# One layer of retention and routed experts: x and the output moved in smaller pieces, VectorE's and TensorE's order changed in two places

## The chip, the cores and the metric

The kernel runs on the 8 cores of one Trainium2 chip. Each core takes two of the 16 batch items (512 tokens of 128 features) and runs the same program on its own data; no core talks to another. The metric is device time in microseconds (us) of one execution, that of the slowest core.

## The reference

`x` is normalised per token (`xn`), then two branches read `xn` and are added to `x`:

```python
xn = layernorm(x)                                   # (16, 256, 128)
# branch 1: retention, 16 heads of 8, decay gamma_h ** (i - j)
q, k, v = xn @ W_q.T, xn @ W_k.T, xn @ W_v.T
attn = einsum('bihd,bjhd->bhij', q, k) * decay / sqrt(8)
y = einsum('bhij,bjhd->bihd', attn, v)
y = group_norm_per_head(y) * gn_weight + gn_bias
a = y @ W_o.T
# branch 2: two rounds over the same 8 experts in 4 groups
z = xn
for _ in range(2):
    zn = rmsnorm(z) * norm_w
    combine = top2_groups_top1_expert(softmax routers of zn)
    h = silu(einsum('td,efd->tef', zn, w1))         # F = 256
    z = z + einsum('ted,te->td', einsum('tef,edf->ted', h, w2), combine)
out = x + a + z
```

All 8 experts are computed densely for every token and weighed by `combine`.

## The kernel before, in words

Tokens lie in four tiles of 128 (`TI`), two per item (`TB`), features on the other axis. Every engine has its own instruction list, written out by hand; tables such as `PE_AT` and `DVE_AT` say at which step (round, k) a piece of the retention branch is put between the experts. A round has 16 steps (8 experts, two halves of F each).

**Start.** SyncE's queue loads x in one transfer (L364), then the first weights `w1`, `w_proj`, more `w1`, the table `tail`, `w2` and `decay`; ScalarE's queue loads the table `head` (L709), which holds the identity, the router and a constant -0.5. VectorE's `layernorm` waits for x and then does, half by half, statistics (L735), aggregates (L738) and `ab` (L740). GpSimd raises `ab` to the power -0.5 (L1065). VectorE normalises tiles 0 and 1 into `zn` (L748), splits the first weights' low part (L754, after ScalarE's high part L624), and normalises tiles 2 and 3. TensorE, which until then multiplies zeros (L594), transposes `zn` (L392). ScalarE and VectorE copy the transposes out as a high and a low part, `zhi` (L631) and `zlo` (L759). The first two `up` products run in halves of the tokens (`half_up`, L440 to L446), all later ones whole (`expert_up`, L424 to L426).

**Steps.** At each step TensorE does an `up` of three products, ScalarE the hidden layer (`hidden`, L653); every other step has an expert's `down` (L452, L454), whose four tiles VectorE weighs and adds (L790, to `z` in round 0 and to `total` in round 1).

**Retention.** Queries and keys are projected at steps 2 and 3, keys times values (`ret_kv`, L509) at 4 and 5. VectorE's `ret_masked` at step 3 multiplies the queries by four masks (`qmask`, L890) and by the decay (`q1`, L893). `ret_k0` (L902) at steps 4 and 5 makes `k0` of item 0 and 1, after ScalarE's copies of v (`ret_v`, L677 and L678). TensorE's `ret_state` (L521, at steps 6 and 7) multiplies `k0` with v; VectorE sums and spreads the result into `state` (L918 to L926). `ret_score` (L538, at steps 8 and 12) needs `qmask`, the keys and all six `state`; VectorE multiplies scores by the decay into `A` (L934).

**Turn.** Between the rounds TensorE runs `ret_av` of an item, a pair of transposes of the new `zn`, then the other item and the other pair (L614 to L617). `ret_av` has three products of `state` with `q1` (L549) and 32 small ones of `A` with v (L554); the trace counts two passes for each. Pair 0 needs tiles 0 and 1 normalised by VectorE (L773), pair 1 tiles 2 and 3. VectorE's group statistics (L942) come after the second `zlo`.

**Round 1.** ScalarE's three router functions (L643 to L646) come after the hidden layer of step 2, the group mean (L682) after that of step 3.

**End.** The last weighings run in the order of `ENDING`: tiles 0 and 1 are complete first, then 2, then 3. SyncE waits for each half and stores it (L376, L377).

Of the kernel before, what the change touches and what calls it, by code (L numbers as in the profile page):

```python
# [24 lines left out]
P = 128  # L25
B, T, D = 16, 256, 128
# [53 lines left out]
    "tanh": ((0, 2), (1, 2)),  # L80
# [10 lines left out]
    "masked": (0, 3),  # L91
# [17 lines left out]
for _table, _items in ((HEAD, (("ident", P), ("minus_half", TI), ("earlier", NG * NG), ("wins_needed", NG),  # L109
                               ("router", NR), ("norm_w", 1), ("gn_w", 1), ("gn_b", 1))),  # L110
                       (TAIL, (("kdecay_tok", STATES * Q), ("qdecay", STATES * Q), ("headmask", P), ("headmean", P),
                               ("own", 2 * QP)))):
    _at = 0
    for _name, _w in _items:
        _table[_name] = (_at, _at + _w)
        _at += _w
# [13 lines left out]
def head_constants():  # L130
    import numpy as np

    return {
        "ident": np.eye(P),
        "minus_half": np.full((P, TI), -0.5),
        "earlier": np.tile((np.arange(NG)[:, None] > np.arange(NG)[None, :]).reshape(1, -1), (P, 1)),
        "wins_needed": np.tile(np.arange(NG)[None] - 1.0, (P, 1)),
    }
# [59 lines left out]
def program(nc, x, head, w_proj, w1, w2, tail, decay, out):  # L198
    with ExitStack() as ctx:
# [19 lines left out]
        half = head_of("minus_half")  # L219
# [67 lines left out]
        s_x = sem("s_x")  # L287
# [70 lines left out]
        @block.sync  # L358
        def _(sp):
            def load_weights(dst, src, g, done):  # L360
                sp.dma_start(dst[:, g * WG:(g + 1) * WG, :], src[g].rearrange("p (k n) -> p k n", k=WG))\
                    .then_inc(done[g], 16)

            sp.dma_start(xin[:].rearrange("p (b t) d -> p b (t d)", b=BC),  # L364
                         x.rearrange("(b p t) d -> p b (t d)", b=BC, t=TB)).then_inc(s_x, 16)
            load_weights(w1nat, w1, 0, s_w1)
            load_weights(w1nat, w1, 1, s_w1)
            sp.dma_start(wproj[:], w_proj.rearrange("p (m n) -> p m n", m=4)).then_inc(s_wproj, 16)
            load_weights(w1nat, w1, 2, s_w1)
            load_weights(w1nat, w1, 3, s_w1)  # L370
            sp.dma_start(tl[:], tail).then_inc(s_tail, 16)
            for g in range(NW):
                load_weights(w2nat, w2, g, s_w2)
            sp.dma_start(decay_sb[:], decay.rearrange("p (g n) -> p g n", g=QUARTERS)).then_inc(s_decay, 16)
            for n, _, tiles in halves():
                sp.wait_ge(s_acc, acc_of(1, LAST, tiles[-1]))  # L376
                sp.dma_start(out.rearrange("(b p t) d -> b p (t d)", b=BC, t=TB)[n],  # L377
                             total[:, tiles[0]:tiles[-1] + 1, :].rearrange("p t d -> p (t d)")).then_inc(s_out, 16)
            sp.wait_ge(s_out, 16 * BC)

        @block.tensor
        def _(pe):
# [158 lines left out]

            def ret_av(b):
                if b == 0:
                    pe.wait_ge(s_q1, BC)
                    pe.wait_ge(s_A, QUARTERS * BC * C // BURST)
                chunks = [yy[:, b * T + c * Q:b * T + (c + 1) * Q] for c in range(C)]

                for c in range(1, C):
                    pe.matmul(chunks[c], state[:, b, c - 1, :], q1[:, b, (c - 1) * Q:c * Q], start=(c == 1),  # L549
                              stop=False, skip_group_check=True)  # L550
                for c, o in enumerate(chunks):
# [48 lines left out]
            for r in range(ROUNDS):  # L600
# [12 lines left out]
                if r == 0:  # L613
                    ret_av(0)  # L614
                    norm_transpose(1, 0)
                    ret_av(1)
                    norm_transpose(1, 1)  # L617

        @block.scalar
        def _(act):  # L620
# [95 lines left out]
            for r in range(ROUNDS):  # L716
                for s in range(K):
                    hidden(r, s)
                    if r == 0 and s == 1:
                        ret_x()  # L720
                    others(r, s)
                if r == 0:
                    square_sum(0)
                    square_sum(1)
                    for n, cols, _ in halves():
                        norm_high(1, n, cols)

        @block.vector
        def _(dve):
            def layernorm():  # L730
                dve.wait_ge(s_x, 16)
                for n, _, tiles in halves():
                    both = slice(tiles[0], tiles[-1] + 1)
# [152 lines left out]
            def ret_masked():  # L886
                dve.wait_ge(s_queries, 1)
                dve.wait_ge(s_tail, 16)
                for n in range(2 * QP):
                    dve.tensor_scalar(qmask[:, n, :], qT[:], tail_of("own")[:, n:n + 1], None, ALU.mult)\  # L890
                        .then_inc(s_qmask, 1)
                for b in range(BC):
# [57 lines left out]
            def others(r, s):  # L950
# [15 lines left out]
                if (r, s) == DVE_AT["masked"]:  # L966
                    ret_masked()
# [39 lines left out]
        def _(pool):  # L1007
# [27 lines left out]
            def group_affine():  # L1035
# [3 lines left out]
                pool.wait_ge(s_gn_mean, 1)  # L1039
                pool.tensor_tensor(gv[:, 0], gmv[:, 0], gmv[:, 0], ALU.mult).then_inc(s_gn, 1)  # L1040
# [19 lines left out]

            pool.memset(k0[:].rearrange("p b c n s -> p (b c n s)"), 0.0).then_inc(s_zero_k, 1)
            pool.wait_ge(s_head, 16)
# [59 lines left out]
```

## Time and profile before

| | |
|---|---|
| median of 3 runs | 83.49 us (83.37 to 84.06) |
| the profiled execution | 83.87 us |
| span of its slowest core (core 7) | 82.1 us; the others 81.2 to 81.6 |
| TensorE products, busy | 75.9 us, 92% of the span |
| VectorE, ScalarE, GpSimd, busy | 50.9, 31.3, 9.2 us |
| DMA | 3.69 MB; HBM read 3.30 MB, written 0.26 MB |
| granted TensorE clock | full in all 40 slices |

The span runs from the first to the last instruction of the slowest core; some 1.8 us of the profiled execution lie around it. A chain of work is the sequence that ended last, followed back from the last instruction: each piece was released by the one before it or follows it on the same engine. "issue" is time in which the engine waited for nothing that the profile shows. In timelines a row merges neighbouring instructions of one line; durations of pipelined matmuls overlap, so the chain's shorter pieces are the ones to add up.

### The profile page before, as it was taken

The page shows a single profiled execution, that of the slowest core. Times are in us where ns is not written, and L with a number is a line of the kernel's source. Part 1 is how long each engine was busy: PE and PEld are TensorE (multiplying, and loading weights), DVE is VectorE, ACT ScalarE, POOL GpSimd, SP SyncE. Part 2 cuts the span into 40 slices and gives each one's busy share as a digit, 9 for nine tenths or more (in the row PEclk, how much of TensorE's full clock was granted, in tenths as well). Part 3 has the DMA queues.
Part 4 walks back from the last instruction along what each step waited for, and adds up shares of the span by engine and source line. Part 5 has one row for each costly group of instructions (what it writes and reads, how often), then busy time and mean ns, then how long its engine had stood idle before and what let it go on. Part 6 is the DMA issues. An engine that isn't in the chain of part 4 may idle for free.

```text
span 82.1 us, 2262 instructions; the slowest of 8 cores (81.2 to 82.1 us)
## 1 busy us (share of the span) xinstructions
PE 75.9 (92%) x752; PEld 66.6 (81%) x752; DVE 50.9 (62%) x188; ACT 31.3 (38%) x65; POOL 9.2 (11%) x25
## 2 busy tenths in 40 slices
PE   2996999999599999999999999999999999999970
PEld 2995778576499889979999998885999989999960
DVE  2739695779979669458837852567454450453770
ACT  3313564878705130522202232457763232520200
POOL 4006500000000000000000330324730000000000
PEclk9999999999999999999999999999999999999999
DMA  0699999100000000000000000000000000000011
GB/s 0 149 214 269 314 307 296 61 8 0 0 0 4 0 8 0 0 0 12 0 0 0 0 8 0 0 8 0 0 0 4 0 8 0 0 0 0 0 64 64
DMA packets 2298, 3.69 MB, mean 45 GB/s; under 512 B 240, under 2 KB 880, under 8 KB 2288
## 3 DMA queue, kind: packets, MB, share of 16 engines
q1 hardware_dynamic: 2144, 3.48, 14.5%
q10 hardware_dynamic: 144, 0.09, 0.7%
q8 instruction: 6, 0.10, 0.5%
q14 instruction: 4, 0.03, 0.2%
HBM read 3.30 MB, written 0.26 MB: 43 GB/s over the span
## 4 chain that ended last, share of the span: by engine, by line
PE 75%; DVE 11%; DMA 5%; issue 4%; DVEq 1%
PE down L452 15%; PE down L454 15%; PE up L424 8%; PE up L426 7%; PE up L425 6%; DMA xin<-x 5%; PE yy L554 3%; PE score L538 2%; PE up L446 2%; PE up L440 2%; PE up L452 2%; DVE qmask L890 2%; PE yy L549 2%; DVE total L790 1%; PE mix L409 1%
## 5 line engine op out<-in xcount | busy, mean ns | idle before, releaser
L653 ACT ACTIVATE hf<-up 128x512 f32<-128x512 f32 x32 | 18.9, 596 | 31.0 <-PE up L426 28.6
L452 PE MATMUL down<-w2nat,hf 128*128 128x128 f32 x112 | 21.7, 275 | 0.0
L454 PE MATMUL down<-w2nat,hf 128*128 128x128 f32 x112 | 21.7, 275 | 0.0
L452 PEld LDWEIGHTS down<-w2nat,hf 128*128 128x128 f32 x112 | 17.9, 191 | 1.1
L454 PEld LDWEIGHTS down<-w2nat,hf 128*128 128x128 f32 x112 | 17.0, 192 | 0.0
L790 DVE SCALAR_TENSOR_TENSOR total<-down,combine_tok,total 128x128 f32<-128x128 f32 x28 | 8.1, 344 | 10.5 <-PE down L454 9.1
L424 PE MATMUL up<-zhi,w1hi 128*128 128x512 f32 x28 | 13.7, 490 | 0.1
L790 DVE SCALAR_TENSOR_TENSOR z_more<-down,combine_tok,z_more 128x128 f32<-128x128 f32 x28 | 8.1, 344 | 4.9 <-PE down L454 4.8
L426 PE MATMUL up<-zlo,w1hi 128*128 128x512 f32 x28 | 11.1, 395 | 0.0
L425 PE MATMUL up<-zhi,w1lo 128*128 128x512 f32 x28 | 11.0, 393 | 0.0
L594 PE MATMUL up<-zeros 128*128 128x256 f32 x30 | 5.6, 367 | 1.6 <-DVE zeros L972 1.6
L424 PEld LDWEIGHTS up<-zhi,w1hi 128*128 128x128 f32 x28 | 5.3, 190 | 1.9 <-issue 1.5
L594 PEld LDWEIGHTS up<-zeros 128*128 128x128 f32 x30 | 5.4, 278 | 1.6 <-issue 1.6
L426 PEld LDWEIGHTS up<-zlo,w1hi 128*128 128x128 f32 x28 | 5.3, 188 | 1.2
L425 PEld LDWEIGHTS up<-zhi,w1lo 128*128 128x128 f32 x28 | 5.3, 190 | 0.7 <-issue 0.5
L1012 POOL TENSOR_TENSOR rstd<-ms,hd 128x2 f32<-128x2 f32 x2 | 1.5, 748 | 37.9 <-DVE squares_dve L767 37.9
L934 DVE TENSOR_TENSOR A<-score,decay_sb 128x512 f32<-128x512 f32 x4 | 2.6, 685 | 1.4 <-PE yy L538 1.4
L1065 POOL TENSOR_TENSOR scales<-ab,hd 128x2 f32<-128x2 f32 (+1 forms) x3 | 2.4, 822 | 5.0 <-DVE ab L740 4.8
L754 DVE TENSOR_TENSOR w1lo<-w1nat,w1hi 128x512 fp32r<-128x512 f32 (+1 forms) x5 | 2.8, 579 | 0.0
L624 ACT ACTIVATE w1hi<-w1nat 128x512 fp32r<-128x512 f32 x4 | 2.5, 628 | 0.6 <-DMA w1nat<-w 0.6
L446 PE MATMUL up<-zlo,w1hi 128*128 128x256 f32 x8 | 2.5, 310 | 0.2
L440 PE MATMUL up<-zhi,w1hi 128*128 128x256 f32 x8 | 2.5, 311 | 0.0
(153 smaller groups left out, 113.4 us busy)
## 6 DMA issues: line engine op xcount, KB each, us to landing
w1nat<-w SPq DMA_DIRECT2D x4, 256.0 KB, 6.5
w2nat<-w SPq DMA_DIRECT2D x4, 256.0 KB, 9.2
tl<-tail SPq DMA_DIRECT2D x1, 322.0 KB, 7.9
xin<-x SPq DMA_DIRECT2D x1, 256.0 KB, 4.2
wproj<-w_proj SPq DMA_DIRECT2D x1, 256.0 KB, 6.7
decay_sb<-decay SPq DMA_DIRECT2D x1, 256.0 KB, 9.2
out<-total SPq DMA_DIRECT2D x2, 128.0 KB, 1.7
hd<-head ACTq DMA_DIRECT2D x1, 83.5 KB, 4.1
```

The source lines that it names most:

```text
L424: pe.matmul(o, w1hi[:, k, :], zhi[:], start=True, stop=False)
L425: pe.matmul(o, w1lo[:, k, :], zhi[:], start=False, stop=False)
L426: pe.matmul(o, w1hi[:, k, :], zlo[:], start=False, stop=True).then_inc(s_up, 1)
L440: pe.matmul(o, w1hi[:, k, :], zhi[:, cols], start=True, stop=False, skip_group_check=True)
L446: mm = pe.matmul(o, w1hi[:, k, :], zlo[:, cols], start=False, stop=True, skip_group_check=True)
L452: pe.matmul(o[:, toks], hf[:, FC * e, toks], w2nat[:, FC * e, :], start=True, stop=False, skip_group_check=True)
L454: return pe.matmul(o[:, toks], hf[:, FC * e + 1, toks], w2nat[:, FC * e + 1, :], start=False, stop=True, skip_group_check=True)
L594: pe.matmul(up[0][:, 0:T], zeros[:, 0:P], zeros[:], start=True, stop=True)
L653: act.activation(hf[:, k, :], up[n % 2][:, :], ACT.Silu).then_inc(s_h, 1)
L754: dve.tensor_tensor(w1lo[:, cols, :], w1nat[:, cols, :], w1hi[:, cols, :].bitcast(F32), ALU.subtract)\
L790: dve.scalar_tensor_tensor(out=dst, in0=src, scalar=combine[:, e // PG, e % PG, t:t + 1], in1=dst, op0=ALU.mult, op1=ALU.add).then_inc(s_a ...
L934: dve.tensor_tensor(A[:, item, first:first + BURST, quarter, :], score_bank[quarter][:, 0:BURST * P].rearrange("p (c n) -> p c n", c=BURST ...
```

## The change

x is loaded by two transfers, one per item, each with its own semaphore, and VectorE waits for each half just before its statistics. The constant -0.5 leaves the head table and is written by GpSimd; `group_affine` takes over the wait for the table. `ret_masked` is cut in two: two masked queries at step 3, two at step 4, where `k0` of item 0 comes first; the decayed queries move to step 10. The products of `state` with `q1`, of both items, run ahead of the turn's first transposes, and the second transposes ahead of item 1's products of `A` with v. ScalarE's router functions of round 1 move behind the hidden layer of step 3. The output's tiles 2 and 3 are stored one by one, the last from ScalarE's queue.

```diff
 ACT_AT = {
-    "tanh": ((0, 2), (1, 2)),
+    "tanh": ((0, 2), (1, 3)),
 DVE_AT = {
-    "masked": (0, 3),
+    "masked": ((0, 3), (0, 4)),
+    "decayed": (0, 10),
...
-        half = head_of("minus_half")
+        half = sb("minus_half", [P, TI])
...
-            sp.dma_start(xin[:].rearrange("p (b t) d -> p b (t d)", b=BC),
-                         x.rearrange("(b p t) d -> p b (t d)", b=BC, t=TB)).then_inc(s_x, 16)
+            for n, _, tiles in halves():
+                sp.dma_start(xin[:, tiles[0]:tiles[-1] + 1, :].rearrange("p t d -> p (t d)"),
+                             x.rearrange("(b p t) d -> b p (t d)", b=BC, t=TB)[n]).then_inc(s_x[n], 16)
...
-            for n, _, tiles in halves():
-                sp.wait_ge(s_acc, acc_of(1, LAST, tiles[-1]))
-                sp.dma_start(out.rearrange("(b p t) d -> b p (t d)", b=BC, t=TB)[n],
-                             total[:, tiles[0]:tiles[-1] + 1, :].rearrange("p t d -> p (t d)")).then_inc(s_out, 16)
-            sp.wait_ge(s_out, 16 * BC)
+
+            sp.wait_ge(s_acc, acc_of(1, LAST, TB - 1))
+            sp.dma_start(out.rearrange("(b p t) d -> b p (t d)", b=BC, t=TB)[0],
+                         total[:, 0:TB, :].rearrange("p t d -> p (t d)")).then_inc(s_out, 16)
+            sp.wait_ge(s_acc, acc_of(1, LAST, TB))
+            sp.dma_start(out.rearrange("(b p t) d -> b t p d", b=BC, t=TB)[1, 0], total[:, TB, :]).then_inc(s_out, 16)
+            sp.wait_ge(s_out, 16 * (BC + 1))
...
+            def ret_earlier():
+                pe.wait_ge(s_q1, BC)
+                pe.wait_ge(s_A, QUARTERS * BC * C // BURST)
+                for b in range(BC):
+                    for c in range(1, C):
+                        pe.matmul(yy[:, b * T + c * Q:b * T + (c + 1) * Q], state[:, b, c - 1, :],
+                                  q1[:, b, (c - 1) * Q:c * Q], start=(b == 0 and c == 1), stop=False,
+                                  skip_group_check=True)
...
                 if r == 0:
+                    ret_earlier()
+                    norm_transpose(1, 0)
                     ret_av(0)
-                    norm_transpose(1, 0)
+                    norm_transpose(1, 1)
                     ret_av(1)
-                    norm_transpose(1, 1)
...
                         norm_high(1, n, cols)
+            act.wait_ge(s_acc, acc_of(1, LAST, TI - 1))
+            act.dma_start(out.rearrange("(b p t) d -> b t p d", b=BC, t=TB)[1, 1], total[:, TI - 1, :])\
+                .then_inc(s_out, 16)
...
             def layernorm():
-                dve.wait_ge(s_x, 16)
                 for n, _, tiles in halves():
+                    dve.wait_ge(s_x[n], 16)
...
-            def ret_masked():
-                dve.wait_ge(s_queries, 1)
-                dve.wait_ge(s_tail, 16)
-                for n in range(2 * QP):
+            def ret_masked(part):
+                if part == 0:
+                    dve.wait_ge(s_queries, 1)
+                    dve.wait_ge(s_tail, 16)
+                for n in range(QP * part, QP * (part + 1)):
                     dve.tensor_scalar(qmask[:, n, :], qT[:], tail_of("own")[:, n:n + 1], None, ALU.mult)
...
+            pool.memset(half[:], -0.5).then_inc(s_half, 1)
             pool.memset(k0[:].rearrange("p b c n s -> p (b c n s)"), 0.0).then_inc(s_zero_k, 1)
-            pool.wait_ge(s_head, 16)
+            pool.wait_ge(s_half, 1)
```

`ret_av` keeps only its products of `A` with v; `ret_decayed` holds the two products into `q1` that `ret_masked` had.

## Rows read from the trace of the kernel before

**Rows 1.** The page: its first line, and the chain's shares by engine.

```profile
span 82.1 us, 2262 instructions; the slowest of 8 cores (81.2 to 82.1 us)
...
PE 75%; DVE 11%; DMA 5%; issue 4%; DVEq 1%
```

**Rows 2.** Timeline of core 7: start us, length us, engine, line, operation, tiles.

```profile
1.54 0.93 SPq L361 DMA_DIRECT2D w1nat<-w  x2
...
5.36 0.49 DVE L735 BATCH_NORM_STATS2 stats<-xin 128x6 f32<-128x128 f32 x2 [1.72 <-DMA xin<-x]
...
6.32 0.48 DVE L735 BATCH_NORM_STATS2 stats<-xin 128x6 f32<-128x128 f32 x2
6.38 0.63 ACT L624 ACTIVATE w1hi<-w1nat 128x512 fp32r<-128x512 f32 x1 [0.64 <-DMA w1nat<-w]
...
7.37 0.60 DVE L748 TENSOR_SCALAR zn<-xin,mv,scales 128x128 f32<-128x128 f32 x2
...
7.87 0.56 PE L392 MATMUL mix<-hd,zn 128*128 128x128 f32 x2 [0.63 <-DVE zn L748]
...
8.38 0.60 DVE L748 TENSOR_SCALAR zn<-xin,mv,scales 128x128 f32<-128x128 f32 x2
...
9.38 0.35 PE L440 MATMUL up<-zhi,w1hi 128*128 128x256 f32 x1
```

**Rows 3.** Timeline of core 4, the same stretch.

```profile
6.77 0.63 ACT L624 ACTIVATE w1hi<-w1nat 128x512 fp32r<-128x512 f32 x1 [1.44 <-DMA w1nat<-w]
...
8.85 0.35 PE L440 MATMUL up<-zhi,w1hi 128*128 128x256 f32 x1
```

**Rows 4.** DMA issues of the page: KB each, median us from issue to landing.

```profile
wproj<-w_proj SPq DMA_DIRECT2D x1, 256.0 KB, 6.7
```

**Rows 5.** Chain of work from 17 to 30 us: start us, us, what.

```profile
18.58 0.75 DVE qmask L890 x2
...
21.70 0.85 PE yy L521 x6
...
25.09 0.61 PE mix L521 x6
...
28.24 0.26 PE score L538 x2
```

**Rows 6.** Timeline of core 7 from 18 to 28 us.

```profile
18.94 0.33 ACT L678 ACTIVATE v<-yy 128x192 f32<-128x192 f32 x1
...
20.31 0.40 PE L426 MATMUL up<-zlo,w1hi 128*128 128x512 f32 x1
...
20.71 0.74 DVE L902 TENSOR_TENSOR k<-yy,tl 64x192 f32<-64x192 f32 x2
...
24.65 1.13 DVE L790 SCALAR_TENSOR_TENSOR z_more<-down,combine_tok,z_more 128x128 f32<-128x128 f32 x4 [0.39 <-PE down L454]
...
26.61 0.48 DVE L910 TENSOR_TENSOR state<-sums,tl 128x128 f32<-128x128 f32 x2
```

**Rows 7.** Chain of work from 46 to 53 us.

```profile
46.68 0.62 PE yy L549 x6
...
48.33 0.37 PE mix L392 x2
...
51.90 0.12 issue
52.02 0.36 PE up L446
```

**Rows 8.** Timeline of core 7, VectorE and ScalarE, from 47 to 57 us.

```profile
47.61 0.48 DVE L773 TENSOR_SCALAR zn<-z_more,rstd 128x128 f32<-128x128 f32 x2
...
56.19 0.60 ACT L653 ACTIVATE hf<-up 128x512 f32<-128x512 f32 x1
```

**Rows 9.** Last store in the timeline; a window ending in clock, DMA share, GB/s.

```profile
80.09 0.34 SPq L377 DMA_DIRECT2D out<-total  x1
...
80.85:81.50 0.65, 0.00 (x0) 0.00 (x0) 0.00 (x0) 0.00 (x0) 0.00 (x0) 1.00 0.60 202
```

More of the change, by code:

```diff
@@ L108 @@
 TAIL = {}
-for _table, _items in ((HEAD, (("ident", P), ("minus_half", TI), ("earlier", NG * NG), ("wins_needed", NG),
+for _table, _items in ((HEAD, (("ident", P), ("earlier", NG * NG), ("wins_needed", NG),
                                ("router", NR), ("norm_w", 1), ("gn_w", 1), ("gn_b", 1))),
@@ L134, in head_constants @@
         "ident": np.eye(P),
-        "minus_half": np.full((P, TI), -0.5),
         "earlier": np.tile((np.arange(NG)[:, None] > np.arange(NG)[None, :]).reshape(1, -1), (P, 1)),
@@ L285, in program @@
                        (LAST, 0): up[0], (LAST, 1): up[1], (LAST, 2): down[1], (LAST, 3): down[0]}
-        s_x = sem("s_x")
+        s_x = [sem(f"s_x_{n}") for n in range(BC)]
+        s_half = sem("s_half")
         s_head = sem("s_head")
@@ L540, in ret_score @@
                 mm.then_inc(s_score, 1)
-            def ret_av(b):
[L543 to L551, printed above, removed]
+            def ret_earlier():
[6 more added lines that the diff above has]
+                                  skip_group_check=True)
+            def ret_av(b):
+                for c in range(C):
+                    o = yy[:, b * T + c * Q:b * T + (c + 1) * Q]
                     for pair in range(QP):
@@ L884, in router, with ret_decayed @@
                     dve.tensor_tensor(picked[:, 1], row(23), picked[:, 0], ALU.subtract).then_inc(s_router, 1)
-            def ret_masked():
-                dve.wait_ge(s_queries, 1)
-                dve.wait_ge(s_tail, 16)
-                for n in range(2 * QP):
+            def ret_masked(part):
[3 more added lines that the diff above has]
+                for n in range(QP * part, QP * (part + 1)):
                     dve.tensor_scalar(qmask[:, n, :], qT[:], tail_of("own")[:, n:n + 1], None, ALU.mult)\
                         .then_inc(s_qmask, 1)
+            def ret_decayed():
                 for b in range(BC):
@@ L965, in others @@
                         weigh(*divmod(n, WHOLE), t)
-                if (r, s) == DVE_AT["masked"]:
-                    ret_masked()
+                for part in due(DVE_AT["masked"], (r, s)):
+                    ret_masked(part)
+                if (r, s) == DVE_AT["decayed"]:
+                    ret_decayed()
                 if (r, s) == DVE_AT["attention"]:
@@ L1039, in group_affine @@
                 pool.wait_ge(s_gn_mean, 1)
+                pool.wait_ge(s_head, 16)
                 pool.tensor_tensor(gv[:, 0], gmv[:, 0], gmv[:, 0], ALU.mult).then_inc(s_gn, 1)
```

## The prediction

> **What bounds the kernel.** I read the page's span and its chain of work first: TensorE makes three quarters of the chain that ended last [rows 1], so time is won only where TensorE stands still, or before it starts and after it stops. The timeline of the first 10 us shows the start: TensorE's first real products, `up` of L440, begin at 9.38 us on the slowest core [rows 2] and at 8.85 us on core 4 [rows 3]. The chain and the timeline around 20 us show its one long wait, for VectorE's `k0` (called `k` in the rows) [rows 5, 6], the chain at 50 us the turn between the two rounds [rows 7], and the end is the store of the last two tiles [rows 9]. Between these places TensorE is dense, so a gain there reaches the end nearly whole, as long as no other engine becomes late.
>
> The sum is made against the profiled execution, 83.87 us: 82.1 us of span and 1.8 us around it. The median shown is 83.49 us, 0.4 us less; I come back to that under the first part.
>
> **Start: x in two transfers, -0.5 without the head.** Before, VectorE starts the statistics at 5.36 us, when all of x has landed, does the second half's from 6.32 us, and normalises tiles 0 and 1 from 7.37 us and tiles 2 and 3 from 8.38 us; the first `up` follows 1.00 us later [rows 2]. The first half's way to its normalisation is 7.37 - 5.36 = 2.01 us, the second half's 7.37 - 6.32 = 1.05 us. Now the first half can land earlier. By how much no row shows: not at all at one end; at the other by the time that 128 KB take, for which the nearest row is the last store, 0.65 us for that size [rows 9]. I take 0.65, since the halves follow one another on one queue: first half at 4.7 us. The second half is issued one issue later; two weight issues take 0.93 us [rows 2], so one is some 0.47. It then starts between 5.36 and 5.83 us. So the first normalisation starts at 4.7 + 2.01 = 6.7, or at the second half's 5.36 (5.83) + 1.05 = 6.4 (6.9) if that is later, the second 8.38 - 7.37 = 1.01 us after it, at 7.7 to 7.9, and `up` 1.00 us after that, at 8.7 to 8.9.
>
> Every load behind x on the sync queue is issued 0.47 us later as well. Only the first weight group has no slack: on core 4 ScalarE splits it at 6.77 us, and `up` follows 2.08 us later, at 8.85 [rows 3]; VectorE needs that split before it may normalise tiles 2 and 3. If the group lands 0 to 0.47 us later, core 4 stands at 8.85 to 9.33, and core 7 at 6.38 + 2.08 = 8.46 to 8.93. So the latest core goes from 9.38 to somewhere in 8.85 to 9.33; I take 8.95 (the group's data wait behind x's on the queue already, so most of a later issue should be covered): **-0.43**, range -0.53 to -0.05. This is mostly the gain of one core whose x came late. The median is 0.38 us under the profiled execution, so I estimate that in usual runs the latest core started nearer to core 4's 8.85; there the term is near 0, and the forecast the same.
>
> The loads behind the first weights have slack (`w_proj` lands 6.7 us after its issue [rows 4] and is used after all half products and the logits). The constant -0.5 from a memset costs GpSimd one small write while it waits for x, and takes the head table out of what the power functions wait for.
>
> The Trainium skill ("DMA: Bandwidth & Descriptors", section Rules for kernel authors) advises against cutting one transfer into two halves that share the same 16 engines, since they serialise. By that rule the second half comes one issue late and nothing else improves: the upper end, about -0.05. That the first half's statistics run meanwhile is this kernel's own matter.
>
> **k0 between the masked queries: -1.2.** Before, VectorE does four masked queries from 18.58 us (two take 0.75), two decayed queries, then `k0` of item 0 from 20.71; TensorE has finished `up` at 20.31 + 0.40 = 20.71 and begins the state products at 21.70 [rows 5, 6]. The six take 0.85 us after this wait but 0.61 where they follow `up` without one (item 1, at 25.09) [rows 5]. Now `k0` comes after two masked queries: 18.58 + 0.80 = 19.38, and its input, ScalarE's copy of v, ends at 18.94 + 0.33 = 19.27 [rows 6]. `k0` takes 0.74 us, so it ends at 20.12; TensorE started 0.25 us after the end of `k0` before (21.45 to 21.70), which makes 20.37. That is before 20.71, so no wait is left: TensorE gains 21.70 - 20.71 = 0.99 and the 0.24 of the slow refill, 1.23 at most. If the cover of 0.34 us fails, part of the 0.99 and the whole 0.24 go back; lower end 0.7. I take **1.2**.
>
> What is late next? VectorE. The score products wait for the six spread states; the last two ended at 26.61 + 0.48 = 27.09, and scores started at 28.24 [rows 5, 6]: 1.15 us of slack, from which TensorE's 1.23 go. But VectorE moves too: it stood idle 0.39 us before the first expert's weighing, waiting for TensorE [rows 6], so it gains at least that: slack 1.15 - 1.23 + 0.39 = 0.3. The two masked queries behind `k0` end near 21, long before the scores. The decayed queries move to the tenth step, where TensorE does not wait for VectorE, and are read in the turn: nothing. Were VectorE late there, they would cost about what two masked queries take, 0.75.
>
> **Turn: -0.1.** TensorE's work is the same: twelve state products, two sets of small ones, four transposes. The new order brings the second pair of transposes ahead of the last set, so `zlo` of the second half is ready when `up` wants it; that removes a wait of 0.12 us and the slow product after it, 0.36 where a pipelined one takes 0.12 [rows 7]: 0.36. On the other side the first transposes are wanted at 46.68 + 2 x 0.62 = 47.92 and would end at 48.29 [rows 7], while VectorE normalises their tiles from 47.61 [rows 8]. In the first round such a pair ended 7.87 + 0.56 - 7.37 = 1.06 us after the normalisation began [rows 2]; with the operation 0.12 us shorter here, that would be 48.55, 0.26 late. Net **-0.1**, range -0.36 to +0.1.
>
> **Tanh one step later: 0.** The odd hidden layer no longer waits for the router's three functions, so one `up` can start earlier. But the next `up` needs the even hidden layer that starts at 56.19 [rows 8], now right behind those functions; I see it end within 0.1 us of before. The router ends at most the 0.60 us of one hidden layer later, and its consumer, the first weighing, has its bank wanted again only two experts on. Bounds: -0.36, a wait with its refill as in the turn [rows 7], to +0.1; I take 0.
>
> **End: -0.15.** Before, the last store is issued at 80.09 us, moves its 128 KB from 80.85 to 81.50 [rows 9] and the span ends at 82.1. Now 64 KB remain after the last tile. If half the bytes take half the time, 0.3 us go; if 128 rows of 512 bytes take as long as 128 rows of 1 KB, nothing goes, and a first store from ScalarE's queue could cost 0.1. I take **-0.15**.
>
> **Sum.** 83.87 - 0.43 - 1.2 - 0.1 - 0 - 0.15 = 81.99, that is **82.0 us**, 1.5 us under the median.
>
> **Rivals.**
> - *First weights late*: the extra issue delays them in full, and the latest core starts at 9.33: 82.4 us. For it: the group already sets the start on core 4 [rows 3]. Against: its data queue behind x's anyway.
> - *The wait moves*: ScalarE's copies or VectorE's states come too late and the k0 term is 0.6, half of it: 82.6 us. This is also the case where the change does not do what it says. Against: slacks of 0.34 and 0.3 us.
> - *Two small stores cost what one large one does*: as many rows, so the data take 0.65 us again, and with a slower queue the end loses 0.1: 82.25 us. The Trainium skill says in the same page (section Issuing engines are not separate DMA queues) that a second issuing engine saves only the issue time; no row yet shows two stores in flight.
> - *Slower*: the first weight group, now third on the queue, lands as `w_proj` did, 6.7 us after its issue [rows 4]: 2.0 + 6.7 = 8.7, so it is split 0.1 later instead of at 6.38, and `up` starts at 8.8 + 2.08 = 10.9 instead of 9.38. That costs 1.5 us and eats the other terms: 83.9 us. It decides from a landing at about 8.65 us on.
>
> **Chances.** Forecast 0.56 (its own range 81.5 to 82.4), weights late 0.16, wait moved 0.13, stores 0.12, slower 0.03. Range: from the forecast with the small terms at their good ends, 81.4, to the moved wait with some bad ends, 82.8. About 1% is what a measurement of this kernel can tell from no change: below 82.66 counts as faster. The forecast, the stores, most of the late weights and six in ten of the moved wait lie there, less a little for what I have not seen: 0.87; within 1% 0.11; slower 0.02.
>
> **What would show it.** No wait of TensorE for `k` before L521, and the six products in 0.61 us; scores starting right after `up`; first `up` of the latest core near 8.95, with its weights split no later than 7 us; no gap before L446 in the turn; the span ending some 1.9 us after the last weighing, whose store was issued 2.0 us before the end. A wait of TensorE for `state`, or a first weight split after 7.3 us, would make it wrong.

## The result, and the profile after

| | before | after |
|---|---|---|
| median of 4 runs each, one chip | 83.53 us (83.37 to 84.06) | 82.48 us (82.30 to 86.51) |
| ratio, 95% interval | | 0.9847 (0.9807 to 0.9887) |
| the profiled execution | 83.87 us | 82.44 us |
| span of its slowest core | 82.1 us (core 7) | 80.7 us (core 3) |
| mean span of the 8 cores | 81.49 us | 80.05 us |

The kernel became 1.05 us faster by the medians, 1.3 us by the ratio, and 1.43 us between the two profiled executions. (The one run of 86.51 us was a disturbed one and is not in the ratio.) The forecast was 82.0 us, so half a microsecond of the forecast gain is missing. It is missing at one place, the start.

The page after: its first line, the chain's shares by engine with the first lines of its list, and the first weights' split (busy, mean ns, then idle time and what ended it).

```profile
span 80.7 us, 2268 instructions; the slowest of 8 cores (79.5 to 80.7 us)
...
PE 82%; DMA 7%; issue 3%; ACT 2%; DVE 2%; SPq 1%; DVEq 0%; ACTq 0%
PE down L456 15%; PE down L458 15%; PE up L428 9%; PE up L430 8%; PE up L429 7%; DMA w1nat<-w 7%; PE yy L562 3%; PE score L500 2%; PE score L542 2%; PE up L444 2%; PE yy L553 2%; PE up L456 2%; PE up L450 1%; DVE total L802 1%; PE mix L413 1%
...
L766 DVE TENSOR_TENSOR w1lo<-w1nat,w1hi 128x512 fp32r<-128x512 f32 (+1 forms) x5 | 2.8, 582 | 2.0 <-ACT w1hi L633 2.0
L633 ACT ACTIVATE w1hi<-w1nat 128x512 fp32r<-128x512 f32 x4 | 2.5, 627 | 3.2 <-DMA w1nat<-w 3.2
```

VectorE's share of the chain fell from 11% [rows 1] to 2%: its wait in the middle is gone. DMA's share went from 5% to 7%, and it is no longer x that the chain waits for but the first weights, `w1nat`. The timeline of core 3, the slowest after, shows why (start us, length us, engine, line, operation, tiles).

```profile
1.07 0.85 SPq L366 DMA_DIRECT2D xin<-x  x2
...
1.97 0.89 SPq L362 DMA_DIRECT2D w1nat<-w  x2
...
3.71 0.49 DVE L747 BATCH_NORM_STATS2 stats<-xin 128x6 f32<-128x128 f32 x2
4.70 0.49 DVE L747 BATCH_NORM_STATS2 stats<-xin 128x6 f32<-128x128 f32 x2
5.73 0.60 DVE L760 TENSOR_SCALAR zn<-xin,mv,scales 128x128 f32<-128x128 f32 x2
...
7.29 0.63 ACT L633 ACTIVATE w1hi<-w1nat 128x512 fp32r<-128x512 f32 x1 [3.17 <-DMA w1nat<-w]
8.03 0.43 DVE L766 TENSOR_TENSOR w1lo<-w1nat,w1hi 128x256 fp32r<-128x256 f32 x1 [1.69 <-ACT w1hi L633]
8.37 0.60 DVE L760 TENSOR_SCALAR zn<-xin,mv,scales 128x128 f32<-128x128 f32 x2
...
9.38 0.35 PE L444 MATMUL up<-zhi,w1hi 128*128 128x256 f32 x1
```

x is 1.6 us earlier than on the slowest core before: the first normalisation starts at 5.73 instead of 7.37 [rows 2]. Then VectorE stands still for 1.69 us, because it must split the first weights ahead of the second normalisation, and those come 0.91 us later than before (7.29 against 6.38). The first half product starts at 9.38 in both. The equality of these two cores is chance, but the means agree: over the 8 cores the statistics start at 3.58 instead of 4.44 us, the first weights are split at 6.56 instead of 6.02, and `up` starts at 8.77 instead of 8.76.

The weights are not the only limit. On core 7 VectorE's second normalisation starts at 7.47 and `up` only at 9.07, 0.94 us after the last of the 30 products of zeros (8.13), which the forecast did not count as a limit. On each core of the two profiles `up` starts 1.00 us after the second normalisation or some 0.94 us after the zeros, whichever is later; the zeros decide on cores 1, 5 and 6 before and on cores 2 and 7 after.

The middle went as forecast. The timeline of core 3, then its chain of work (start us, us, what):

```profile
18.95 0.33 ACT L687 ACTIVATE v<-yy 128x192 f32<-128x192 f32 x1
...
19.46 0.75 DVE L918 TENSOR_TENSOR k<-yy,tl 64x192 f32<-64x192 f32 x2
...
25.97 0.48 DVE L926 TENSOR_TENSOR state<-sums,tl 128x128 f32<-128x128 f32 x2
```

```profile
20.48 0.24 PE up L430
20.72 0.61 PE yy L525 x6
...
26.79 0.23 PE up L430
27.02 0.26 PE score L542 x2
...
45.46 1.29 PE yy L553 x12
46.75 0.07 issue
46.81 0.50 PE mix L396 x2
...
50.98 0.12 PE up L450
```

`k0` ends at 20.21, and TensorE takes the six state products right behind `up`, in 0.61 us where they took 0.85 [rows 5]. The last state is ready at 26.45 and the scores start at 27.02, right behind an `up`. They started at 28.24 [rows 5], from the same 9.38: 1.22 us won. In the turn the first transposes now wait 0.07 us and take 0.50 where they took 0.37 [rows 7], but no pause is left ahead of `up` L450.

The end of core 3, by its timeline:

```profile
78.01 0.72 DVE L802 SCALAR_TENSOR_TENSOR total<-down,combine_tok,total 128x128 f32<-128x128 f32 x2
78.43 0.34 SPq L382 DMA_DIRECT2D out<-total  x1
78.81 0.36 ACTq L737 DMA_DIRECT2D out<-total  x1
```

The last weighing ends at 78.73, the last store is issued at 78.81 and the span ends at 80.68: 1.95 us, where it was 80.02 to 82.1, 2.08 us, before.

### The profile page after: what moved, and what is told of

It is laid out like the page before. It is cut to its first block, busy times and chain, and to the rows that moved or that the text cites. A ratio compares the mean times of both kernels' runs of the same rounds, so it can differ in the third digit from the quotient of the medians.

```text
span 80.7 us, 2268 instructions; the slowest of 8 cores (79.5 to 80.7 us)
## 1 busy us (share of the span) xinstructions
PE 75.1 (93%) x752; PEld 66.3 (82%) x752; DVE 51.0 (63%) x188; ACT 31.2 (39%) x65; POOL 9.2 (11%) x26
## 4 chain that ended last, share of the span: by engine, by line
PE 82%; DMA 7%; issue 3%; ACT 2%; DVE 2%; SPq 1%; DVEq 0%; ACTq 0%
PE down L456 15%; PE down L458 15%; PE up L428 9%; PE up L430 8%; PE up L429 7%; DMA w1nat<-w 7%; PE yy L562 3%; PE score L500 2%; PE score L542 2%; PE up L444 2%; PE yy L553 2%; PE up L456 2%; PE up L450 1%; DVE total L802 1%; PE mix L413 1%
## 5 line engine op out<-in xcount | busy, mean ns | idle before, releaser
L1030 POOL TENSOR_TENSOR rstd<-ms,minus_half 128x2 f32<-128x2 f32 x2 | 1.5, 749 | 38.3 <-DVE squares_dve L779 38.3
L1085 POOL TENSOR_TENSOR scales<-ab,minus_half 128x2 f32<-128x2 f32 (+1 forms) x3 | 2.4, 811 | 3.4 <-DVE ab L752 3.1
L542 PEld LDWEIGHTS score<-qmask,kT 32*64 32x64 f32 x64 | 1.9, 130 | 0.7 <-issue 0.7
```

The lines of the kernel that those rows point to most:

```text
L542: mm = pe.matmul(o, kT[rows, toks], qmask[rows, side::2, toks], start=True, stop=True, tile_position=(QROWS * quarter, Q * side), skip_gro ...
```

## The experiments

The question is where the start's gain went, and whether the other terms are what the trace suggests. Each run leaves a trace of all 8 cores, so the tables give means over the cores: the start of the statistics, of the first weights' split, of the first half product, and the stretch from the end of the last weighing to the end of the span.

**One part alone.** The `k0` move alone, put into the kernel before:

```diff
-    "masked": (0, 3),
+    "masked": ((0, 3), (0, 4)),
+    "decayed": (0, 10),
```

> The kernel before with only k0 between the masked queries (and the decayed queries at the tenth step). Theory: this one move carries the change, 1.2 us of the 1.3 to 1.4; 82.3 us, and TensorE's six state products follow the up product without a wait, 0.61 us long. Rival: part of it comes from the start; then this kernel gains 0.6 us or less and stands near 82.9 us.

Measured: 82.54 us, ratio 0.9852 (0.9820 to 0.9884). From the first `up` to the last weighing's end it takes 69.40 us in the mean, against 70.63 before: 1.23 us. So this one part alone brings as much as the whole change.

The start alone, put into the kernel before:

```diff
-            sp.dma_start(xin[:].rearrange("p (b t) d -> p b (t d)", b=BC), ...).then_inc(s_x, 16)
+            for n, _, tiles in halves():
+                sp.dma_start(xin[:, tiles[0]:tiles[-1] + 1, :]..., x...[n]).then_inc(s_x[n], 16)
...
+            pool.memset(half[:], -0.5).then_inc(s_half, 1)
```

> The kernel before with only x in two transfers and the -0.5 from a memset. Theory: the statistics start about 0.9 us earlier on the mean core (3.6 instead of 4.5 us) but the first weight group lands about 0.5 us later and holds the second normalisation, so the first up product starts on the mean core within 0.15 us of before and the time is within 0.3 us of before (83.2 to 83.8). Rival: the start does bring what its term promised, 0.4 us, and the changed kernel loses it elsewhere; then this kernel is at 83.1 us or below and its latest core starts at 8.95 us or earlier in the profile.

Measured: 84.20 us, ratio 1.0069 (1.0042 to 1.0097): slower (83.2 to 83.8 us expected). The profiled execution took 85.03 us, 0.8 above this median, so its delays are on the large side. The timeline of its slowest core, 3:

```profile
3.56 0.42 DVE L736 BATCH_NORM_STATS2 stats<-xin 128x6 f32<-128x128 f32 x2
...
8.47 0.63 ACT L625 ACTIVATE w1hi<-w1nat 128x512 fp32r<-128x512 f32 x1 [4.46 <-DMA w1nat<-w]
9.21 0.42 DVE L755 TENSOR_TENSOR w1lo<-w1nat,w1hi 128x256 fp32r<-128x256 f32 x1 [3.10 <-ACT w1hi L625]
...
10.55 0.36 PE L441 MATMUL up<-zhi,w1hi 128*128 128x256 f32 x1
```

x landed early and VectorE waited 3.10 us for the split. In the mean the split came at 7.22 us (before: 6.02) and `up` at 9.30 (before: 8.76). The start's term is a loss.

The changed kernel once more, and with VectorE's second normalisation ahead of the low part of the weights, which takes the split out of the way of x's second half:

> The changed kernel once more, as the one that the others are set beside: 82.3 to 82.5 us. In its profile the first weight split starts on most cores between 6.2 and 7.3 us again, if the later issue is what delays it; between 5.2 and 6.8 us, as in the kernel before, if the late weights were chance.

```diff
-            weights_low(0, slice(0, TB))
             layernorm_apply(zn, 0, 2, range(TB, TI), s_zn)
+            weights_low(0, slice(0, TB))
```

> The changed kernel with VectorE's second normalisation ahead of the split of the first weights' low part. Theory: the late weights cost time because that split stands in VectorE's queue before the second normalisation; without it the second normalisation starts near 6.9 us on all cores instead of 7.3 to 8.4, and the first up product is limited by the warm-up products (their end plus 1.1 us) and by the high part (its start plus 1.2 us): 8.0 to 9.1 us, mean 8.4 instead of 8.77; time 0.2 to 0.4 us less than the changed kernel. Rival: TensorE needs the low part at its second product anyway, so the start moves but the time stays within 0.1 us.

Measured: 82.82 us, 0.9878 (0.9850 to 0.9907), and 82.66 us, 0.9854 (0.9808 to 0.9901). The new order puts the second normalisation at 7.03 instead of 7.77 us, but `up` starts at 8.94 in the mean (8.4 expected), 8.82 without it: it needs the weights themselves (one core had them split at 9.05 us), and on six cores of this run it starts 0.94 us after the end of the zero products. With the zeros in its way, this run can't tell what the order is worth.

**x in one transfer, all else as changed.**

```diff
-            for n, _, tiles in halves():
-                sp.dma_start(xin[:, tiles[0]:tiles[-1] + 1, :]..., x...[n]).then_inc(s_x[n], 16)
+            sp.dma_start(xin[:].rearrange("p (b t) d -> p b (t d)", b=BC), x...).then_inc(s_x[0], 16)
```

> The changed kernel with x loaded by one transfer as before, everything else kept (k0, turn, tanh, stores, the memset). Theory: the second transfer delays the first weights and costs about half a microsecond; without it the first weight split starts near 6.0 us on the mean core (6.6 to 7.2 with two transfers) and the time is 0.1 to 0.2 us below the kernel with k0 alone, 82.2 us or a ratio near 0.982. Rival: the slow start of the kernel with x alone was chance; then this is no faster than the changed kernel (ratio 0.986 to 0.988).

Measured: 82.09 us, ratio 0.9818 (0.9792 to 0.9844). That is better than both runs of the changed kernel; the interval overlaps that of the first (0.9807 to 0.9887) and not that of the second (0.9850 to 0.9907). The split comes at 5.86 us in the mean, 0.70 us earlier, but `up` at 8.71, only 0.06 earlier: on cores 0 to 3 it now waits for the zero products. What the DMA engines do in the windows from 3 to 6 us tells the difference. Last three columns: granted clock, DMA share, GB/s. First the changed kernel, core 3:

```profile
3.00:3.50 0.50, 0.50 (x5) 0.50 (x4) 0.50 (x1) 0.00 (x0) 0.00 (x0) 1.00 1.01 304
3.50:4.00 0.50, 0.50 (x4) 0.50 (x4) 0.44 (x3) 0.08 (x1) 0.00 (x0) 1.00 1.34 125
4.00:4.50 0.50, 0.50 (x4) 0.50 (x4) 0.47 (x4) 0.13 (x1) 0.00 (x0) 1.00 0.14 4
4.50:5.00 0.50, 0.50 (x5) 0.50 (x4) 0.40 (x3) 0.00 (x0) 0.09 (x1) 1.00 0.02 8
5.00:5.50 0.50, 0.50 (x5) 0.50 (x5) 0.46 (x3) 0.00 (x0) 0.50 (x1) 1.00 0.98 246
```

Then the same core with x in one transfer, and its split:

```profile
3.50:4.00 0.50, 0.50 (x4) 0.50 (x4) 0.14 (x1) 0.00 (x0) 0.00 (x0) 1.00 1.02 354
4.00:4.50 0.50, 0.50 (x4) 0.50 (x4) 0.48 (x3) 0.21 (x1) 0.00 (x0) 1.00 2.22 299
4.50:5.00 0.50, 0.50 (x5) 0.50 (x4) 0.38 (x4) 0.12 (x1) 0.00 (x0) 1.00 1.22 45
5.00:5.50 0.50, 0.50 (x4) 0.50 (x4) 0.50 (x4) 0.50 (x1) 0.28 (x1) 1.00 0.00 0
```

```profile
4.88 0.63 ACT L632 ACTIVATE w1hi<-w1nat 128x512 fp32r<-128x512 f32 x1 [0.45 <-DMA w1nat<-w]
```

In both kernels the engines work in a first burst, then move next to nothing for half a microsecond or more (below: the pause), then go on. In the changed kernel x's halves and the head table have landed by 4.04 us, and most of the group, issued at 1.97, moves after the pause: up to 4.5 us the engines moved 95 GB/s in the mean, 428 kB, of which x and the head are 346, so at most 82 of the group's 262 kB. With x in one transfer the burst lasts until about 4.75 us, and the group is in it on this core. Of 8 cores the split starts before 5.7 us on 4 before, on 3 with `k0` alone, on 3 with x in one transfer; with x's halves ahead of the group, on none of 48 cores (the changed kernel twice, the start alone, the new order on VectorE, and the two runs below that undo the turn and the tanh step). In these six executions the split's mean is 6.56 to 7.22 us, 6.89 in all. In the four with x in one transfer and the group issued at 1.54 (before, `k0` alone, this one, and the last one below) it is 5.84 to 6.02, 5.92 in all. Cutting x cost the group 0.97 us, where the later issue is 0.43.

**The order of the transfers.** The first weight group between x's halves:

```diff
             for n, _, tiles in halves():
                 sp.dma_start(xin[:, tiles[0]:tiles[-1] + 1, :]..., x...[n]).then_inc(s_x[n], 16)
-            load_weights(w1nat, w1, 0, s_w1)
+                if n == 0:
+                    load_weights(w1nat, w1, 0, s_w1)
```

> The changed kernel with the first weight group issued between the two halves of x. Theory: what delays the weights is their place in the queue, so the split starts near 6.0 us again; x's second half then lands later, statistics of it at 5.0 to 5.5 us, second normalisation near 7.5 us, first up product 8.5 us on the mean core (8.8 in the changed kernel). Rival: the two small transfers of x slow everything behind them, wherever the weights stand: split still near 6.7 us.

Measured: 83.56 us, 0.9982 (0.9968 to 0.9997). The split comes at 5.89 us again, but now x's second half is third: its statistics start at 6.90 us in the mean (4.55 in the changed kernel; 5.0 to 5.5 expected), and `up` at 9.94. Here what stands third is late as well, though it is only 128 KB of x.

The group from ScalarE's queue, ahead of the head table:

```diff
+            act.dma_start(w1nat[:, 0:WG, :], w1[0].rearrange("p (k n) -> p k n", k=WG)).then_inc(s_w1[0], 16)
             act.dma_start(hd[:], head).then_inc(s_head, 16)
```

> The changed kernel with the first weight group issued from ScalarE's queue, ahead of the head table; x's halves stay the first two transfers of the sync queue. Theory (the third place on one queue): the split starts below 5.6 us in the mean, the statistics stay at 3.6 to 3.8, the second normalisation starts near 6.7 instead of 7.64, and the first half product waits for the end of the warm-up products alone (7.4 in the mean, and 0.94 us after it), so 8.35 instead of 8.77, and a time of about 82.1 us. Rival (x, the head and the group share the same 16 engines, and their 594 KB take as long from two queues as from one): the split at 6.0 or later and the second half's statistics half a microsecond later, a time as that of the changed kernel, 82.4 to 82.8.

Measured: 83.59 us, 0.9983 (0.9963 to 1.0002). This did not show what it was meant to: ScalarE's list has the head table's rounding ahead of the split, and the head, now last, came late itself. On core 0:

```profile
8.31 0.21 ACT L720 ACTIVATE router_w<-hd 128x12 fp32r<-128x12 f32 x1 [5.54 <-DMA hd<-head]
8.43 0.61 ACT L632 ACTIVATE w1hi<-w1nat 128x512 fp32r<-128x512 f32 x1
```

When the group itself landed, the list of DMA issues tells (KB, us from issue to landing), here of core 6:

```profile
w1nat<-w ACTq DMA_DIRECT2D x1, 256.0 KB, 2.9
```

Issued at 1.34 us, it landed 2.9 to 5.0 us later on the 8 cores, at 4.8 us in the mean; in the changed kernel it landed at 6.5. So ahead of the head table on ScalarE's queue the group came early, and the split stood behind the head in ScalarE's list. But x's second half came late (statistics at 5.69 us in the mean, 4.55 in the changed kernel), although it was second on its queue. The other queue made no room: another transfer was late instead.

**Place or time of the issue.** Two kernels with x in one transfer. In one a transfer of 16 bytes stands between x and the group, which makes the group third and issues it at about 2.0 us; in the other SyncE waits for the end of GpSimd's clearing of `k0` first, so that the group is second, issued at 1.92.

```diff
+            sp.dma_start(tiny[:], x[0:1, 0:4]).then_inc(s_x[1], 16)
             load_weights(w1nat, w1, 0, s_w1)
```

> The changed kernel with x in one transfer, and a transfer of 16 bytes issued between x and the first weight group. It moves no data worth counting; it makes the first weight group the third transfer on the sync queue, as in the changed kernel, and issues it at about 2.0 us instead of 1.54. Three readings of why that group came late in the changed kernel (its split at 6.56 to 7.07 us in the mean over the cores, against 5.84 and 5.86 with x in one transfer). Place: what stands third on the queue is served only after a pause of the DMA engines; the split starts at 6.6 or later here. Issue time: what is issued after about 1.9 us misses the first burst and waits for the end of the pause; 6.6 or later here too. Neither, only 0.45 us of lost time: 6.3. In each case the statistics start near 4.4.

```diff
+            sp.wait_ge(s_zero_k, 1)
             load_weights(w1nat, w1, 0, s_w1)
```

> The changed kernel with x in one transfer; the sync queue waits for the end of GpSimd's clearing of k0 (about 1.85 us) before it issues the first weight group, so that this group is still the second transfer of the queue, but is issued at about 1.95 us instead of 1.54. Place: the split moves by 0.4 us, from 5.85 to 6.25 in the mean. Issue time: it moves to 6.6 or later, as in the changed kernel and in the run with the 16 bytes between. The two runs together tell the place from the time of the issue; statistics at 4.4 in both, and times between 82.1 and 82.7 us.

| | issued, us | split, mean (range), us | before 5.7 us | time, ratio |
|---|---|---|---|---|
| x in one transfer | 1.54 | 5.86 (4.88 to 6.57) | 3 of 8 | 82.09, 0.9818 |
| the same, issued late | 1.92 | 6.07 (4.87 to 6.92) | 2 of 8 | 82.43, 0.9866 |
| 16 bytes between | 1.96 to 2.06 | 6.63 (6.14 to 7.13) | 0 of 8 | 82.85, 0.9891 |
| changed kernel | 1.97 | 6.56 (6.18 to 7.29) | 0 of 8 | 82.48, 0.9847 |

By the split a transfer of 16 bytes does what the second half of x does. By the DMA engines it does not. Core 3 with the 16 bytes between:

```profile
3.50:4.00 0.50, 0.50 (x4) 0.50 (x4) 0.15 (x1) 0.00 (x0) 0.00 (x0) 1.00 1.26 344
4.00:4.50 0.50, 0.50 (x4) 0.50 (x4) 0.00 (x0) 0.00 (x0) 0.00 (x0) 1.00 2.04 246
4.50:5.00 0.50, 0.50 (x5) 0.50 (x4) 0.24 (x2) 0.08 (x1) 0.00 (x0) 1.00 0.00 0
```

Up to 4.5 us the engines moved 75 to 104 GB/s in the mean on each of the 48 cores with x's halves ahead of the group. With the 16 bytes between it was 120 to 131 on five of 8 cores: 540 kB or more, of which x and the head are 346, so most of the group's 262 kB if the queue is served in order. Its split started at 6.42 us or later on these cores all the same. So the two groups are late in different ways, and this run does not show that the third place is what delays the group in the changed kernel.

An issue 0.38 us later at second place costs 0.21 us in the split's mean, and on two cores the group still lands within the first burst; so a later issue alone need not miss it. The evidence is thin: one execution of 8 cores each, told apart by 0.56 us, where the split's mean ran from 6.56 to 7.22 us over executions of the changed start, and the two ratios' intervals overlap (0.9832 to 0.9899 and 0.9850 to 0.9932). What makes the pause, and whether place, bytes or time of issue decides which transfer has to sit it out, is open.

**The small terms.** The old turn, with the last store from SyncE's queue; and the old tanh step, with the old two stores:

```diff
+                    ret_earlier(0)
                     ret_av(0)
                     norm_transpose(1, 0)
+                    ret_earlier(1)
                     ret_av(1)
                     norm_transpose(1, 1)
...
-            act.dma_start(out...[1, 1], total[:, TI - 1, :]).then_inc(s_out, 16)
+            sp.dma_start(out...[1, 1], total[:, TI - 1, :]).then_inc(s_out, 16)
```

> The changed kernel with the turn's old order, and with the last tile stored from the sync queue too. Theory: from the first product of state and q1 to the last half product of up the old order takes 0.1 us more (6.05 us against 5.99); the end, from the last weighing to the end of the span, is within 0.1 us of the changed kernel's 1.97, because the sync queue is free again 0.04 us before the last tile is ready. Rival for the turn: it takes 0.3 us more, since the wait and the refill before L446 come back whole. Rival for the end: the second queue is what shortens it, and it takes 2.1 us or more.

```diff
-    "tanh": ((0, 2), (1, 3)),
+    "tanh": ((0, 2), (1, 2)),
...
+                         total[:, TB:TI, :].rearrange("p t d -> p (t d)")).then_inc(s_out, 16)
```

> The changed kernel with the router's functions of round 1 behind the hidden layer of step 2, and with the two stores of the kernel before. Theory: the stretch from the last half product of up to the first down of round 1 stays within 0.1 us of 5.14 us; the end takes 2.1 us instead of 1.97. Rival for tanh: the functions now delay the even hidden layer, which stands in the changed kernel's chain; without the move the stretch is 0.15 us or more shorter.

Both were profiled only. Their starts were late (`up` at 9.15 and 8.96 us in the mean), so their stretches are compared and not their times. From the first of the turn's `yy` products to the end of the last half product: 6.21 us with the old order and 6.21 before, 6.20 to 6.22 on all 8 cores of both. With the new order 6.09 us in the changed kernel, 6.13 in its second run; but single cores took 6.05, 6.15 or about 6.43. Over all ten executions here with the new order the means run from 6.04 to 6.29, 6.16 in all, so the order is worth some 0.05 us, less than these means scatter. On the slow cores TensorE stops once in the second half's products, here core 3 of the kernel with x in one transfer:

```profile
50.05 0.28 PE L449 MATMUL up<-zlo,w1hi 128*128 128x256 f32 x1
...
50.55 0.28 PE L443 MATMUL up<-zhi,w1hi 128*128 128x256 f32 x1 [0.22 <-issue]
```

Its inputs had been ready since 49.56 (`zlo`), and the profile shows nothing that it waits for; this cause is open.

From there to the first `down` of round 1: 4.98 us with the old tanh step, in the changed kernel and before. The step is worth nothing either way.

The end, from the last weighing to the end of the span, in the mean: 2.08 us before, 2.14 with the old stores, 2.08 with three stores from one queue, 2.01 and 1.97 in the changed kernel's two runs. Over all runs here it is 2.08 to 2.14 in the four with the old stores and 1.94 to 2.02 in the nine with the new ones. With all three on SyncE's queue the last is issued 0.13 us after its weighing ends (79.41), not 0.08, on all 8 cores. Its queue is not free 0.04 us before the last tile is ready, as expected, but 0.04 us after it (on core 3 of the changed kernel 78.43 plus 0.34, against 78.73). Core 1, the slowest of that run:

```profile
79.11 0.34 SPq L382 DMA_DIRECT2D out<-total  x1
79.54 0.38 SPq L384 DMA_DIRECT2D out<-total  x1
```

**A version that beats both.** x in one transfer, and 24 instead of 30 products of zeros:

```diff
-WARM = 30
+WARM = 24
```

> The changed kernel with x in one transfer, and 24 instead of 30 warm-up products. Theory: with x in one transfer the cores whose warm-up ends at 7.7 to 8.2 us are the late ones (half products 0.94 us later); six products of 0.22 us fewer free them, and each core starts 1.0 us after its second normalisation: 8.45 in the mean instead of 8.71, the latest near 8.95 instead of 9.12, a time of 81.9 us against 82.09. Rival: the granted clock of TensorE falls in the longer pause before the first transposes, or the first products run slow without the warm-up, and the time is 82.3 or more.

Measured: 81.87 us, ratio 0.9783 (0.9756 to 0.9810), the fastest here. `up` starts at 8.40 us in the mean (8.71 with 30), as expected, the granted clock stays at 0.997 or more on all cores, and the stretch from `up` to the last weighing's end is no longer for it, 69.29 us where it was 69.36 with 30.

## Why the prediction was right or wrong

**The time** was 0.5 us too low (82.0; measured 82.48, and 82.44 profiled, where the sum had 81.99), but within the range and faster, as forecast. Point by point, against the profiled execution:

| step | forecast | between the profiles | by the experiments |
|---|---|---|---|
| start | -0.43 | 0.00 | mean `up`: +0.53 alone, a loss; +0.01 and +0.05 in the changed kernel's two runs |
| `k0` | -1.2 | -1.22 | -1.23 |
| turn | -0.1 | -0.06 (core 7 to core 3) | -0.05, mean of ten executions (-0.17 to +0.08) |
| tanh | 0 | 0 | 0 |
| end | -0.15 | -0.13 | -0.13, mean of nine executions against four |

**Start: wrong.** The step that failed is the one on the weights: "the group's data wait behind x's on the queue already, so most of a later issue should be covered". They didn't wait behind x's data alone. The split came 0.91 us later between the two slowest cores and 0.55 us in the mean, more than the whole later issue of 0.43 us, and 0.97 us later over the ten executions above. The other half of the step was wrong in the harmless direction: the first half of x started its statistics at 3.7, not 4.7, and 0.86 us earlier in the mean, so the bound of 0.65 us on what half the bytes save was no bound. What happened is the rival *First weights late*, which gave 82.4 us, even to its price; but its reason, the issue, was too small a one, and that its price fits is luck. What the runs showed in its place: with x's halves ahead, most of the group moves only after 4.5 us, on core 3 after a pause of the DMA engines. That cutting x delays the group by more than the issue is shown, by 48 cores against 32; why it does is open.

The step left out a second limit, the zero products. They alone held core 7 to 9.07 us, so the latest core would have missed 8.95 even with early weights, and with x in one transfer it took six products fewer to bring the mean `up` from 8.71 to 8.40. I had named a first split after 7.3 us as a sign against the prediction: core 3 had 7.29, and with the start alone three cores had 7.39 to 8.47.

The Trainium skill ("DMA: Bandwidth & Descriptors", section Rules for kernel authors) advises against two transfers to disjoint halves of the partitions, as they share the 16 engines and serialise. Here each half has all 128 partitions and half of the columns, a neighbouring case. The advice holds for it (the start alone 1.0069 of before; 0.9818 with one transfer, 0.9847 and 0.9878 with two), but the halves did not come later for it: by the windows of core 3 nearly all of x was through by 4 us, and the price was paid by the transfer behind them.

**`k0`: right**, by each of its parts: no wait before L525, 0.61 us for the six, `k0` done at 20.21 us (forecast 20.12), ahead of the end of `up` at 20.72, scores right behind `up` with the last state 0.57 us ahead of them, where 0.3 had been left by the estimate. The rival *The wait moves* is out.

**Turn: right in its two mechanisms, half its size.** The pause ahead of `up` went (0.36 us), the first transposes became late (0.07 us, and 0.13 for a slow refill). Not foreseen was the stop of about 0.22 us that some cores have later; it takes the gain back there, so that 0.05 us of 0.1 are left in the mean.

**Tanh: right**, to 0.01 us.

**End: right, and a little less than forecast.** From its issue to the end of the span the smaller last store takes 1.86 to 1.94 us (means of the nine executions), where the larger one took 2.01 to 2.07 (four): some 0.14 less. So the rival *Two small stores cost what one large one does* is out. The second queue has its part: with three stores from one queue the last one takes 1.95 us but is issued later, and the end is 2.08 us, as before. The rival's rule that a second engine saves only the issue ("Issuing engines are not separate DMA queues", in the Trainium skill's page "DMA: Bandwidth & Descriptors") fits what was measured, since the issues are what stood in the way: 79.11 plus 0.34, then 79.54, behind a weighing that ended at 79.41.

## What to carry to other kernels

Cutting a load so that its first consumer starts early can delay the load behind it by more than an issue, here by 0.97 us where the issue took 0.43: find the transfer that binds the start after the cut, and look what stands ahead of it. List every limit of the start, a filler on the waiting engine too. Where TensorE waits once for a short operation of another engine, look at what that engine does before it and move what is wanted later; the gain here was the whole wait and the slow refill behind it. Of five parts one alone brought as much as all together, and one was a loss, so measure the parts apart.

## What the runs showed of the hardware

- At the start the DMA engines have a pause of half a microsecond or more (no more than 8 GB/s from 4.0 to 5.0 us on core 3), with transfers issued 2 us earlier still waiting. With x's halves ahead of it the first weight group was split at 6.18 us or later on all 48 cores; with x in one transfer and the group issued at 1.54 it was split before 5.7 us on 13 of 32.
- The same 30 products of zeros took 5.43 us on one core and 6.55 on another:

```profile
1.65 5.43 PE L602 MATMUL up<-zeros 128*128 128x256 f32 x30 [1.65 <-DVE zeros L990]
```

```profile
1.64 6.55 PE L601 MATMUL up<-zeros 128*128 128x256 f32 x30 [1.64 <-DVE zeros L989]
```

The first is core 3 of the changed kernel, the second core 3 with x in one transfer. The products start 0.21 us apart at first and 0.12 us apart later, and the step comes at 5.2 us on the first core and at about 7.8 on the second; before it TensorE did nothing but these products. In the same window, first on the one core and then on the other (busy us and count of these products, the same for their weight loads, then clock, DMA share, GB/s):

```profile
5.40:6.60 1.20, 1.20 (x12) 1.20 (x12) 1.00 0.95 229
5.40:6.60 1.20, 1.20 (x7) 1.20 (x7) 1.00 0.42 114
```

On the second core 27 products take 5.76 us, 0.213 us each: 256 columns in that time are 1.2 a nanosecond, which is the lower of TensorE's two levels, 1.2 and 2.4 GHz. The view's clock column reads 1.00 for either pace, so at the start the pace tells the level and the column does not; that holds for the first slices of the page before as well. Over the 8 cores of the changed kernel the step lies between 4.8 and 7.7 us. So a filler that ends safely before x on one core holds back the first products on another, by 0.3 us in the mean here.
